# Joins between stages, and which engine computes the pass's residual, in a two-layer transformer kernel

**Profiler page.** How to read it: one execution, slowest core, us unless ns; L and a number is a source line. 1 busy time by engine, 2 the same in 40 slices (tenths; PEclk the granted TensorE clock), 3 DMA queues, 4 the chain that set the end, 5 groups by cost and what they waited for, 6 DMA issues and landing times. The chain is left out here.

```text
span 1383.8 us, 24815 instructions
## 1 busy us (share of the span) xinstructions
PE 1051.7 (76%) x7196; PEld 794.3 (57%) x7196; DVE 866.7 (63%) x3536; ACT 789.2 (57%) x1745; POOL 676.6 (49%) x728
## 2 busy tenths in 40 slices
PE   5899899999861989995678589998999437777620
PEld 3445454545440889994457567777777325555510
DVE  3467677776653444444886457888886635555558
ACT  3988797988840566663455078888886112222210
POOL 1022424233333355554454024888888747777740
PEclk8999999999985899997999767778787559999965
DMA  3121412120114577772443211222111156656547
GB/s 126 63 71 36 177 36 67 38 65 25 42 37 147 159 222 226 227 234 99 130 154 106 82 47 44 66 63 66 48 29 31 43 143 183 184 180 179 181 166 231
DMA packets 101990, 154.16 MB, mean 111 GB/s; under 512 B 19136, under 2 KB 81168, under 8 KB 101600
## 3 DMA queue, kind: packets, MB, share of 16 engines
q1 hardware_dynamic: 80064, 119.95, 28.4%
q0 software_dynamic: 18176, 29.96, 6.4%
q10 hardware_dynamic: 3616, 2.66, 0.7%
HBM read 101.57 MB, written 50.85 MB: 110 GB/s over the span
## 5 line engine op out<-in xcount | busy, mean ns | idle before, releaser
L776 ACT ACTIVATE arena<-v_all,hq 128x325 f32<-128x325 f32 x656 | 302.3, 552 | 0.0
L1368 POOL DMA_INDIRECT y_d<-y_t,goal_u x152 | 147.6, 971 | 61.8 <-issue 43.2
L1338 POOL DMA_INDIRECT xs_d<-xr,slot_u x144 | 154.8, 1075 | 39.7 <-issue 39.1
L488 POOL DMA_INDIRECT y_d<-arena,goal_u x96 | 98.7, 1028 | 106.7 <-issue 74.7
L586 PE MATMUL bank<-arena,wa 128*32 128x325 f32 x1312 | 146.2, 451 | 0.0
L468 POOL DMA_INDIRECT xs_d<-xq,pos_u x96 | 100.4, 1046 | 36.7 <-issue 27.3
L459 POOL TENSOR_TENSOR rs<-ve,neghalf 128x3 f32<-128x3 f32 x16 | 14.1, 881 | 177.5 <-DVE ve L898 177.5
L1536 PE MATMUL bank<-w_t,h_t 128*128 128x128 f32 x304 | 54.8, 305 | 51.3 <-DVE h_t L1910 51.0
L693 PE MATMUL bank<-arena 128*128 128x128 f32 x768 | 93.4, 275 | 0.0
L693 PEld LDWEIGHTS bank<-arena 128*128 128x128 f32 x768 | 89.6, 192 | 0.0
L1529 PE MATMUL bank<-xT_t,w_t 128*128 128x256 f32 x304 | 84.3, 402 | 1.9 <-issue 1.2
(11 more groups left out here) (317 smaller groups left out, 2853.8 us busy)
## 6 DMA issues: line engine op xcount, KB each, us to landing
arena<-in_w SPq DMA_DIRECT2D x48, 578.0 KB, 3.9
w_t<-in_w SPq DMA_DIRECT2D x76, 192.0 KB
x_t<-xs_d SPq DMA_DIRECT2D x76, 131.0 KB
yg<-y_d SPq DMA_DIRECT2D x16, 576.0 KB, 5.1
v_all<-in_patches SPq DMA_DIRECT2D x16, 492.5 KB, 3.8
arena<-xs_d SPq DMA_DIRECT2D x48, 130.0 KB
arena<-y_d SPq DMA_DIRECT2D x16, 384.0 KB
o_d<-arena SPq DMA_DIRECT2D x16, 204.0 KB, 2.4
```

The source lines that it names most:

```text
L488: pool.indirect_dma_start(y_d, at, y_sb[:, i % NYS, j * D:(j + 1) * D], None).then_inc(y_saved[i % NYS].sem, 16)
L776: last = nc.scalar.activation(th[:, (NQUAD * b + q) % NQ, n - first, :], hk[:, b % 2, :], ACT.Tanh, bias=hq[:, b % 2, GROUPS[n]:GROUPS[n] ...
L1338: pool.indirect_dma_start(xs1_d, at, xr[0:rows, b % NX, n // K1, :], None).then_inc(put1[b % NX].sem, 16)
L1368: pool.indirect_dma_start(y1_d, at, y_t[:, i % NYS, j * D:(j + 1) * D], None).then_inc(y1_saved[i % NYS].sem, 16)
```

**Starting point.**

| what | before |
|---|---|
| time, median (three runs) | 1385.1 us |
| time of the profiled execution / its span | 1385.62 us / 1383.8 us |
| busy over the span: PE, DVE, ACT, POOL | 1051.7, 866.7, 789.2, 676.6 us |
| source stage, 657 to 755 us: PE, DVE, POOL busy | 76.11, 80.70, 50.67 us of 98 |
| first operation of the second block; first `turn_out` on PE | 770.48 us; 790.03 us |
| first row store of the pass in the chain that ended last | 856.49 us |
| landing of the last row store of the pass | 1126.2 us |
| one round, 946.6 to 964.4 us: PE, DVE, ACT, POOL busy | 15.80, 15.51, 13.62, 15.21 us of 17.8 |
| GpSimd's add of the residual (L1346), 11 in 871 to 1066 us | 11.0 us, 999 ns each |
| DVE waits before the second block's first operation | 12.37 us |

**Reference program.**

```python
h = _L0_tok_ref(x, ...); h = concatenate([h, txt], axis=1)     # 16 x 325 x 128
h = h + _L0_attn_ref(_layernorm(h), ...)      # softmax attention with a small tanh network on the scores
h = h + _L0_ffn_ref(_layernorm(h), ...)       # 8 experts of width 512, top 2 by softmax, gelu
h = h + _L1_attn_ref(_layernorm(h), ...)      # retention, 8 heads; its second half is cut below
h = h + _L1_ffn_ref(_layernorm(h), ...)       # 16 experts of width 128, top 3 by sigmoid + bias, and a shared one
...
# _L1_attn_ref, from the head outputs o on
o = (o - mu) / sqrt(((o - mu) ** 2).mean(-1) + 1e-06)          # per head
o = silu(g) * o
o = o @ wo.T + bo
x = _ln(src + o, n0_g, n0_b, 1e-05)
h = gelu(x @ fc1_w.T + fc1_b)
h = _ln(h, ln_ffn_g, ln_ffn_b, 1e-06)
h = h @ fc2_w.T + fc2_b
return _ln(x + h, n1_g, n1_b, 1e-05)
...
# _L1_ffn_ref
shared_out = swiglu(xf @ shared_gate_up.T) @ shared_down.T
affinity = sigmoid(xf @ gate_w.T)
_, sel = top_k(affinity + expert_bias, 3)
...
out = shared_out + routed_out
```

**Change tried.**

- Both blocks are built without the drain of GpSimd at their end.
- Layer 0's unused rows are stored half by ScalarE's queue and half by SP's, where all came from ScalarE's. In both layers only the weights of the first two tiles are loaded before the first tile rows, and the others alternate with the rows.
- In the source stage GpSimd waits for VectorE's small operation on the root (`nm_ok`) before it begins the large bias additions.
- The heads' decay products are not all done before the pass: three of them stand at the end of each of its first three rounds.
- The residual of the pass (`residual`, a product and a sum of 128x384) is computed by VectorE, one round later than GpSimd did it.
- The steps of the pass stand in another order on all four engines, and some of them at another offset (`mix_in` a round later on VectorE, `narrow` a round later on PE, `root_rows` and the first three row stores a round later on GpSimd, `choose` and `add_shared` a round later on VectorE).

```diff
--- before.py
+++ after.py
@@ -327,7 +327,7 @@
-            block = l0.enter_context(nc.Block())
+            block = l0.enter_context(nc.Block(no_gpsimd_drain=True))
@@ -388,13 +388,20 @@
                 need(sp, misc_full, B - 1, 3)
+                sp.wait_ge(pad_ok.sem, 1)
+                for e in range(E0 // 2, E0):
+                    r = sp.value_load(pad[0:1, e:e + 1], min_val=0, max_val=E0 * CAP0 - TM)
+                    sp.dma_start(xs_d[bass.ds(r, TM), :].rearrange("(p j) d -> p j d", j=2), unused).then_inc(padded.sem, 16)
                 need(sp, tables_ok, 0, 1)
-                for i in range(NW):
-                    weights(i)
+                weights(0)
+                weights(1)
                 sp.wait_ge(spare.sem, 32)
...
                 saved(sp, scattered, B, K0)
-                for i in range(NW):
+                tokens(0)
+                tokens(1)
+                for i in range(2, NW):
+                    weights(i)
                     tokens(i)
@@ -516,6 +523,7 @@
                         root_source(s + 1)
+                        need(pool, nm_ok, s + 1, 1)
                     if s < B:
@@ -815,7 +823,7 @@
                 act.wait_ge(pad_ok.sem, 1)
-                for e in range(E0):
+                for e in range(E0 // 2):
                     r = act.value_load(pad[0:1, e:e + 1], min_val=0, max_val=E0 * CAP0 - TM)
@@ -1252,7 +1260,7 @@
-            block = l1.enter_context(nc.Block())
+            block = l1.enter_context(nc.Block(no_gpsimd_drain=True))
@@ -1282,12 +1290,15 @@
                 sp.wait_ge(tables1_ok.sem, 1)
-                for i in range(NW1):
-                    weights(i)
+                weights(0)
+                weights(1)
                 sp.wait_ge(padded1.sem, padded1.at(E1, 0))
...
                     sp.wait_ge(s.sem, s.at(len(range(j, B, NX)), 0))
-                for i in range(NW1):
+                tokens(0)
+                tokens(1)
+                for i in range(2, NW1):
+                    weights(i)
                     tokens(i)
@@ -1337,28 +1348,19 @@
-                def residual(b):
-                    if on(b):
-                        hb = h_all[:, b * SP:(b + 1) * SP]
-                        pool.wait_ge(x2_ok.sem, x2_ok.at(b, 1))
-                        nc.gpsimd.tensor_tensor(x3[:], x2[:], n1g.unsqueeze(1).broadcast_to([P, NC, D]), ALU.mult).then_inc(x3_ok.sem, 1)
-                        pool.wait_ge(x3_ok.sem, x3_ok.at(b, 1))
-                        nc.gpsimd.tensor_tensor(hb, hb, x3[:].rearrange("p c d -> p (c d)"), ALU.add).then_inc(hx_ok.sem, 1)
-
                 def root_rows(b):
...
                 for s in range(B + 5):
+                    root_rows(s - 3)
                     root(s - 2, fve, frs, lvar_ok, lrstd_ok)
+                    scatter(s - 5, 0, 3)
+                    root(s - 2, cve, crs, cvar_ok, crstd_ok)
                     scatter(s - 5, 3, 6)
-                    root(s - 2, cve, crs, cvar_ok, crstd_ok)
+                    root(s, ave, ars, avar_ok, arstd_ok)
                     scatter(s - 5, 6, NS1)
-                    residual(s - 2)
-                    root(s, ave, ars, avar_ok, arstd_ok)
-                    scatter(s - 4, 0, 3)
-                    root_rows(s - 2)
@@ -1492,24 +1494,24 @@
-                for h in range(NH):
-                    head(h)
-                for s in range(B + 4):
+                for s in range(B + 5):
+                    narrow(s - 2)
+                    place(s - 5)
+                    narrow_squares(s - 2)
+                    shared_up(s - 4)
                     turn_hat(s - 1)
+                    route(s - 4)
                     widen(s - 1, 0)
+                    turn_back(s - 1)
                     shared_down(s - 4)
-                    turn_back(s - 1)
                     widen(s - 1, 1)
...
                     widen(s - 1, 3)
-                    place(s - 4)
+                    turn_rows(s - 3)
                     project(s)
-                    turn_rows(s - 3)
-                    narrow(s - 1)
-                    route(s - 3)
-                    shared_up(s - 3)
-                    narrow_squares(s - 1)
+                    for h in range(3 * s, min(3 * s + 3, NH)):
+                        head(h)
@@ -1627,24 +1629,24 @@
                 for s in range(B + 5):
+                    gelu(s - 3, 3)
+                    group_roots(s - 1)
                     gelu_squares(s - 3)
+                    normalise(s - 4, [x2[:, c, :] for c in range(NC)], [x2[:, c, :] for c in range(NC)], crs, cnm, cnm_ok, x2_ok)
+                    squares(s)
+                    turned_rows(s - 5)
+                    normalise(s - 2, [x_pre[:, c, :] for c in range(NC)], [x_pre[:, c, :] for c in range(NC)], ars, anm, anm_ok, xhat_ok)
+                    copy(s - 5, gate[:, 0:S], banks[5][:, 0:S], gu_full, silu_ok, ACT.Sigmoid)
+                    turned_hat(s - 2)
                     affinity(s - 5)
-                    copy(s - 5, gate[:, 0:S], banks[5][:, 0:S], gu_full, silu_ok, ACT.Sigmoid)
-                    group_roots(s - 1)
-                    normalise(s - 2, [x_pre[:, c, :] for c in range(NC)], [x_pre[:, c, :] for c in range(NC)], ars, anm, anm_ok, xhat_ok)
-                    turned_hat(s - 2)
+                    turned_shifted(s - 2)
+                    gelu(s - 2, 0)
                     expert_rows(s - 4)
-                    turned_shifted(s - 2)
-                    number(s - 4)
-                    gelu(s - 2, 0)
                     turned_back(s - 2)
...
                     turned_out(s - 1)
-                    gelu(s - 2, 3)
-                    normalise(s - 3, [x2[:, c, :] for c in range(NC)], [x2[:, c, :] for c in range(NC)], crs, cnm, cnm_ok, x2_ok)
-                    turned_rows(s - 4)
-                    squares(s)
+                    number(s - 5)
@@ -1781,6 +1783,15 @@
                     variance(cve, means[1], cvar_ok)
+
+                def residual(b):
+                    if not on(b):
+                        return
+                    hb = h_all[:, b * SP:(b + 1) * SP]
+                    dve.wait_ge(x2_ok.sem, x2_ok.at(b, 1))
+                    nc.vector.tensor_tensor(x3[:], x2[:], n1g.unsqueeze(1).broadcast_to([P, NC, D]), ALU.mult).then_inc(x3_ok.sem, 1)
+                    dve.wait_ge(x3_ok.sem, x3_ok.at(b, 1))
+                    nc.vector.tensor_tensor(hb, hb, x3[:].rearrange("p c d -> p (c d)"), ALU.add).then_inc(hx_ok.sem, 1)
@@ -1851,22 +1862,23 @@
                 for s in range(B + 6):
+                    mix_in(s - 4)
+                    add_shared(s - 6)
+                    choose(s - 6)
+                    spread(s - 1)
+                    add_source(s - 2)
+                    shift(s - 4, means[1], crs, cnm, crstd_ok, cnm_ok)
+                    centre(s)
+                    weigh(s - 6)
+                    shift(s - 2, means[0], ars, anm, arstd_ok, anm_ok)
+                    residual(s - 4)
+                    residual_stats(s - 4)
+                    wide_stats(s - 3)
+                    gated(s - 1)
                     positions(s - 6)
-                    add_source(s - 2)
-                    spread(s - 1)
-                    residual_stats(s - 4)
-                    shift(s - 2, means[0], ars, anm, arstd_ok, anm_ok)
-                    choose(s - 5)
-                    wide_stats(s - 3)
                     shared_hidden(s - 5)
                     shift(s - 4, means[2], hrs, hnm, hrstd_ok, hnm_ok)
-                    gated(s - 1)
-                    mix_in(s - 3)
-                    centre(s)
-                    shift(s - 3, means[1], crs, cnm, crstd_ok, cnm_ok)
-                    weigh(s - 5)
-                    add_shared(s - 5)
-                    for h in range(4 * s, min(4 * s + 4, NH)):
+                    for h in range(max(3 * s - 6, 0), min(max(3 * s - 3, 0), NH)):
                         keep_head(h)
```

**Predicted.** GpSimd was taken to bound the pass's 17.7 us rounds, with VectorE next at 16.6. Terms of -17, -9, -8, -3 and -3 us made -40, 1345 us; with an allowance for losses 1347, 8 in 10 between 1322 and 1369.

**After the run.** New time over old: 0.9872, so faster.

The changed kernel takes 1366.51 us (median of 4 runs, 1365.69 to 1369.08) against 1383.67 us for the kernel before beside it: a ratio of 0.9872, 95% interval 0.9847 to 0.9898. That is 17 us faster. The forecast was 1347 us, 38 us less than the 1385.1 us on which it was made.

What follows compares the result with a forecast made beforehand.

Steps and rivals of the forecast that it cites:

- GpSimd sets the round of the pass: Pass, steady rounds: GpSimd sets the 17.7 us round; without two operations of about 1.0 us it could turn in 15.7.
- VectorE's list would be 16.6 us with the residual: Pass: VectorE becomes the next limit, so a round takes 16.6 us, 1.1 us less in some 15 rounds, -17 us.
- 0.7 us of relief: Pass, VectorE: about 0.7 us a round saved because a small operation no longer runs beside GpSimd's large ones.
- The new order: Pass: no gain of its own claimed; feared ScalarE or TensorE waits, round over 18 us, near 1395 us; chance slower 0.05.
- The heads' products: Start of the pass: 13.0 us before the first projection, spread over three rounds to fill waits, -9 us.
- The source stage: Source stage: VectorE's small operation falls from 0.96 to 0.17 us, half a microsecond in 16 batches, -8 us.
- GpSimd's drain: Gap between the blocks: shrinks by an estimated 3 us without the drain.
- Unused rows split over two queues, and early loads of tile rows: Unused-row stores and token loads: split and earlier loads together give 3 us once.
- The tiles and the final sum stay: Expert tiles and final sum after the pass: no change in time claimed.
- The terms for the joins: Outside the pass: source stage -8 us, GpSimd's drain -3 us, split unused rows and earlier loads -3 us.
- the terms for the pass: Within the pass: shorter rounds -17 us and spread heads -9 us.

Runs made afterwards that it cites:

- the joins alone: Kernel before plus no GpSimd drain in both blocks, split unused rows, earlier token loads, GpSimd's source-stage wait; pass untouched: 1372.12 us, ratio 0.9896.

**Why the prediction was right in direction and wrong in size.**

The kernel got 17 us faster (1383.67 to 1366.51 us, ratio 0.9872, 0.9847 to 0.9898), and 38 us were forecast. The main cause of the outcome is the joins: the kernel before with the joins alone, its pass untouched, ran 13.0 us faster (1372.12 against 1385.16 us). The main cause of the shortfall is that the pass's round didn't get shorter: 17.73 us before, 17.74 us after, because VectorE, which received the residual, already had a list of 17.6 us, as long as GpSimd's.

- *GpSimd sets the round of the pass, and taking two operations of 1.0 us away leaves it 15.7 us.* Half true. GpSimd was full: in nine rounds (159.54 us) it waited 0.3 us for another engine. But it was not alone. With its two operations nearly removed (1.6 us a round less) in the old order, the round fell by 0.5 us only, to 17.22, although that cut shortened VectorE's operations too. And in the changed kernel GpSimd's own list is 16.5 us and not 15.7 (125.71 us busy and 22.8 us of issue gaps in nine rounds), since its small roots became slower (`l_ars` from 873 to 1113 ns).
- *VectorE's list would be 16.6 us with the residual, so the round falls by 1.1 us in 15 rounds, -17 us.* This is the step that failed, by two of its terms. The sum was 15.1 us busy, 1.12 us of residual, 0.7 us of relief, and the rest, 1.1 us, for the gaps between VectorE's instructions. The gaps are 2.0 us. And the 15.1 us divided a stretch of 195 us by 11 rounds although that stretch reaches into the end of the pass, where VectorE's first steps have no batch left; in nine whole rounds VectorE was busy 140.38 of 159.54 us, 15.6 us a round. Its waits for other engines in these nine rounds (releaser, us in total, times, longest) were:

```profile
DVE l_stg L204 <- POOL h_all L1346: 0.5, 1, 0.5
DVE spot L1844 <- PE bank L1492: 0.4, 1, 0.4
DVE rscore L1811 <- ACT aff L1554: 0.4, 1, 0.4
```

  That is 1.3 us, 0.1 us a round. The other 2.0 us a round of idle time are gaps between its own instructions, which come in every round, so its list was 17.6 us long before the change, beside a round of 17.73. The change took 1.08 us of stretched small operations from it (`l_ave` 866 to 191 ns, `gve` 584 to 183 ns, means of the nine rounds) and added 1.11 us of residual: 139.72 us busy in nine rounds, 15.5 us, and 2.1 us of gaps make 17.6 again. What VectorE still waits for others in them:

```profile
DVE h_all L1816 <- PE bank L1486: 1.4, 2, 0.8
```

  The experiment that shows it: with VectorE's residual cut by 0.79 us a round, the round fell by 0.71 us, to 17.03 us, and the kernel took 1357.77 us, 9 us less. A larger cut on TensorE, to a quarter of the products of one sum of squares (24 us less busy in 195 us), moved the round by 0.1 us.
- *The new order.* It was not priced by itself. With the residual moved to VectorE in the old order, the kernel is 0.4% faster than before and its round stays at 17.9 us. The pass as a whole is 6 us shorter in the trace, at its ends and not in the steady rounds: batch 0 to 3 take 47.0 us instead of 49.1, batch 12 to 15 take 47.3 us instead of 52.1, and from the last of them to the first tile load the pass is 1.3 us longer. No run had the new order alone, so that the order gives these 6 us is not shown.
- *The heads' products, spread over three rounds instead of standing in front of the pass, -9 us.* Mis-sized. The first transpose on TensorE comes 4.8 us earlier after the block's start (14.7 instead of 19.6 us), and the 9 us supposed that nothing else stood there; in its place TensorE waits for the first batch's norm on VectorE and ScalarE, and batch 0's `mix_in` is only 0.7 us earlier after the block's start. With the heads back in front the pass was 4.7 us longer in the trace, but the times can't confirm it.
- *The source stage, where VectorE's small operation comes ahead of GpSimd's bias additions, -8 us.* The operation fell from 0.96 to 0.17 us as forecast, but the stretch moved to other operations of VectorE (1.77 to 2.24 us), and a round gave 0.24 us instead of 0.5: 15 rounds of it make 3.6, and the marks leave 2.1 us for the stage together with layer 0's tiles (12.9 less 4.7 and 6.1).
- *GpSimd's drain, -3 us.* It gave 6.1 us: VectorE's wait in front of the second block went from 12.37 to 6.30 us.
- *Unused rows split over two queues, and early loads of tile rows, -3 us.* 4.7 us in layer 0, the two together: eight stores in one queue took 9.54 us to issue, and four in each of two took 4.93 and 5.30 us.
- *The tiles and the final sum stay.* Yes: from the first load of tile rows to the first load of result rows 207.9 us before and 207.5 us after.

The terms for the joins added up to 14 us and measured 12.9 us, by errors that cancelled, which is luck; the terms for the pass added up to 26 us and measured 6.2 us.

**What to carry to other kernels.**

Before work is moved from a full engine to another, price the other's whole list in one round: round length less its waits for other engines, from the waits and not from its busy time, since the gaps between dependent small instructions (here 2.0 us beside 15.6 us busy) repeat in every round. Read it over whole steady rounds of that engine, not over a stretch in which some of its steps have already ended. A busy share of 87% can be a full engine (139.72 of 159.70 us here), while one of 92% need not be the limit (TensorE's 147.57 us). And joins between stages are cheap to measure by themselves: here the second block began 12.2 us earlier with the joins alone, and the kernel took 13.0 us less.

**What the runs showed of the hardware.**

An instruction of VectorE that waits for the one before it costs more than its duration. In the changed kernel's timeline:

```profile
945.47 0.56 DVE L1727 SCALAR_TENSOR_TENSOR og<-og,gsum 128x384 f32<-128x384 f32 x1
945.95 0.30 DVE L1845 TENSOR_TENSOR gains<-pick,aff 128x144 f32<-128x144 f32 x1
...
946.78 0.55 DVE L1792 TENSOR_TENSOR x<-x,wl 128x384 f32<-128x384 f32 x1
947.36 0.56 DVE L1794 TENSOR_TENSOR h_all<-h_all,x 128x384 f32<-128x384 f32 x1
948.07 0.68 DVE L204 BATCH_NORM_STATS2 l_stg<-h_all 128x6 f32<-128x128 f32 x3
```

`gains` waits for nothing of the instruction before it and starts 0.48 us after that one's start, before its end. The residual's sum waits for its product and starts 0.58 us after it, and the statistics behind it 0.71 us after the sum. So the residual costs 1.29 us of VectorE's list where the two durations say 1.11. The Trainium skill, "VectorE: DVE Perf Modes", section "The DRAIN you can't avoid", reports that eight copies took the same time with a semaphore behind each as with one behind the last only. The rows above are another comparison: two different pairs of instructions, of which only one waits. So they neither confirm nor contradict it; what they show is 0.58 us against 0.48 us behind operations of the same shape.

The two engines stretch each other's operations in both directions. With GpSimd's full residual beside them, VectorE's `gve` (128x24, from two tensors) took 585 ns and its `l_ave` (128x3, from one tensor) 883 ns; with that residual cut to three columns they took 183 and 169 ns. In the changed kernel GpSimd's small roots grew: `l_ars` from 873 to 1113 ns, `l_hrs` from 886 to 1066 ns. The residual on VectorE is not what stretches `l_ars`: with VectorE's residual cut to three columns it still took 1090 ns (`l_hrs` 918 ns). In both kernels `l_ars` runs beside VectorE's 128x384 products on `og`, and with the old order and the small residual on GpSimd it was `l_crs` that stood beside them and took 1121 ns, with `l_ars` at 872 ns. The Trainium skill, "SBUF — State Buffer", section "Who interferes with whom", says that a VectorE instruction with two SBUF inputs contends with a GpSimd instruction that reads SBUF. The numbers of `gve` and of the products on `og`, which read two tensors, agree with it. `l_ave` reads one tensor, so that sentence does not explain its 883 ns: the runs show that GpSimd's residual stretches it, and leave open how.
